# A graph network's setup: SyncE's stores and load-backs of a round, issued in the middle of the next round

## The diff under test

In each round SyncE issues the stores of the round before (weights, left-overs) and the loads that come back from the grid before it waits for the round's last one-hots, no longer behind that wait and the window loads. The load-back now also waits for `dst_used`, since VectorE may still be reading `dst_two`. The window loads and the store of the round's own grid stay behind the wait. Nothing else differs.

```diff
         def windows(i, u, known):
             q = i * 6 + u
+            if not (known and q == 0):
+                store_weights(q - 1)
+                store_left(q - 1)
+                if not (known and q == 1):
+                    sp.wait_ge(lo_used, q - 1)
+                    sp.sem_inc(sp_ran, 1)
+                    sp.wait_ge(dst_used, q - 1)
+                    sp.sem_inc(sp_ran, 1)
+                load_back(q - 1)
             sp.wait_ge(left_made, q + 1)
             sp.sem_inc(sp_ran, 1)
             sp.wait_ge(own_made, q + 1)
             sp.sem_inc(sp_ran, 1)
             if not (known and q + 2 >= WPAIRS):
                 load_windows(q + 2, u % 2)
-            if not (known and q == 0):
-                store_weights(q - 1)
-                store_left(q - 1)
-                if not (known and q == 1):
-                    sp.wait_ge(lo_used, q - 1)
-                    sp.sem_inc(sp_ran, 1)
-                load_back(q - 1)
             store_grid(q)
```

## What the kernel has to compute

```python
edge_index = jnp.stack([src, dst])
x = _layernorm(x + _L0_gnn_ref(x, ..., src, dst, edge_type_4))   # 4 gated steps, messages by edge type
x = _layernorm(x + _L1_gnn_ref(x, edge_index, ...))               # two GIN convolutions
x = _layernorm(x + _L2_gnn_ref(x, ..., edge_index))               # GCN with batch norm
x = _layernorm(x + _L3_gnn_ref(x, edge_weight, ..., src, dst))    # mean with edge weights
# each step gathers rows and sums them by target, as in
msgs = transformed[etypes, src]
a = jax.ops.segment_sum(msgs, dst, num_segments=num_nodes)
```

## The kernel as it stood

| | before |
|---|---|
| time, median of 3 runs | 8002.11 us (7992.56 to 8003.66) |
| span of the profiled execution | 8015.5 us |
| busy, whole span: VectorE / TensorE / ScalarE / GpSimd | 82% / 78% / 43% / 58% |
| 1000 to 1500 us (setup): VectorE / TensorE / ScalarE busy | 402.57 / 364.68 / 236.47 us of 500 |
| 1000 to 1500 us: granted TensorE clock, DMA share | 0.85 of full, 0.18 |
| chain that ended last: DVE / PE / DMA / SyncE's queue | 39% / 25% / 13% / 3% |

### Its profile

How to read it: one execution, slowest core, us unless ns; L and a number is a source line. 1 busy time by engine, 2 the same in 40 slices (tenths; PEclk the granted TensorE clock), 3 DMA queues, 4 the chain that set the end, 5 groups by cost and what they waited for, 6 DMA issues and landing times.

```text
span 8015.5 us, 316068 instructions
## 1 busy us (share of the span) xinstructions
PE 6233.8 (78%) x130387; PEld 5488.1 (68%) x130388; DVE 6560.7 (82%) x14038; ACT 3454.0 (43%) x9794; POOL 4638.7 (58%) x4207
## 2 busy tenths in 40 slices
PE   3777777759988888888888878876778877765888
PEld 2444444438887888788788867766667767755777
DVE  7888888858887888788788878877879988886888
ACT  1544444444444444444455544322233432225665
POOL 2444444436665666566576757667765547755554
PEclk8888888879999999999999999988889999987998
DMA  3211111138878888888888888888888888856776
GB/s 96 78 55 55 55 55 55 60 97 214 214 209 222 224 218 227 221 224 219 227 213 211 213 239 270 258 261 251 264 258 227 228 239 255 255 159 189 209 209 178
DMA packets 939886, 1525.13 MB, mean 190 GB/s; under 512 B 339529, under 2 KB 568042, under 8 KB 935581
## 3 DMA queue, kind: packets, MB, share of 16 engines
q1 hardware_dynamic: 698812, 875.20, 37.9%
q10 hardware_dynamic: 126656, 456.61, 17.0%
q0 software_dynamic: 113056, 174.29, 11.9%
HBM read 966.21 MB, written 539.36 MB: 188 GB/s over the span
## 4 chain that ended last, share of the span: by engine, by line
DVE 39%; PE 25%; DMA 13%; DVEq 8%; issue 8%; ACT 4%; SPq 3%; POOL 0%; ACTq 0%; POOLq 0%
DVE work L2199 8%; PE ps_agg L1315 8%; DMA work<-bounce_f 6%; DVE work L2193 5%; PE ps_pair L1298 4%; DVE work L2162 4%; DMA bounce_f<-work 4%; DVEq L2197 4%; DVE work L1982 2%; PE ps_turn L1198 2%; DVE work L2176 2%; PE ps_gate L1198 2%; PE ps_gate L1373 2%; PE ps_agg L1337 2%; DVE work L1974 2%
## 5 line engine op out<-in xcount | busy, mean ns | idle before, releaser
L1108 POOL DMA_INDIRECT work<-node_rows,work x3528 | 3876.4, 1099 | 2160.4 <-issue 1253.0
L1298 PE MATMUL ps_pair<-rows_now,work 128*128 128x64 bf16 x44064 | 1687.8, 197 | 342.7 <-DMA work<-src_onehots 203.8
L1315 PE MATMUL ps_agg<-work 128*128 128x64 bf16 (+1 forms) x40866 | 1517.4, 197 | 507.5 <-DVE work L2199 454.9
L1298 PEld LDWEIGHTS ps_pair<-rows_now,work 128*128 128x128 fp8e4 x44064 | 1569.2, 101 | 367.3 <-issue 355.3
L1315 PEld LDWEIGHTS ps_agg<-work 128*128 128x128 bf16 (+1 forms) x40866 | 1425.8, 100 | 571.9 <-issue 568.1
L2193 DVE TENSOR_TENSOR work<-work 128x320 f32<-128x320 f32 (+1 forms) x1862 | 1120.4, 644 | 410.6 <-DMA work<-bounce_f 408.6
L1579 ACT ACTIVATE work<-ps_pair 120x512 f32<-120x512 f32 x1632 | 955.6, 587 | 1121.9 <-PE ps_pair L1298 920.3
L2199 DVE TENSOR_TENSOR work<-work 128x320 f32<-128x320 f32 (+1 forms) x1862 | 1118.4, 644 | 82.4 <-issue 3.9
L2162 DVE TENSOR_TENSOR work<-iota_bf,dl_all 128x640 bf16<-128x640 bf16 (+1 forms) x1862 | 1113.4, 641 | 24.1 <-issue 16.3
L1337 PE MATMUL ps_agg<-work 128*128 128x64 bf16 x27048 | 1062.7, 195 | 42.2 <-issue 40.8
L1337 PEld LDWEIGHTS ps_agg<-work 128*128 128x128 bf16 x27048 | 962.4, 99 | 130.4 <-issue 50.0
(11 more groups left out here) (362 smaller groups left out, 9280.6 us busy)
## 6 DMA issues: line engine op xcount, KB each, us to landing
bounce_f<-work ACTq DMA_DIRECT2D x918, 480.0 KB
work<-bounce_f SPq DMA_DIRECT2D x882, 480.0 KB
work<-src_onehots SPq DMA_DIRECT2D x918, 256.0 KB
work<-node_rows,work POOLq DMA_INDIRECT x3528
hs<-grid_vals SPq DMA_DIRECT2D x49, 960.0 KB, 5.1
rows_now<-node_rows SPq DMA_DIRECT2D x42, 768.0 KB, 8.0
src_onehots<-work SPq DMA_DIRECT2D x17, 1536.0 KB, 7.5
work<-left_recs SPq DMA_DIRECT2D x882, 20.0 KB
```

Of the source, the lines that this page charges most:

```text
L1108: pool.indirect_dma_start(out=ring[:, at.slot6() * LB + b, 0:3 * H], out_offset=None, in_=table_of(at.p), in_offset=bass.IndirectOffsetOnA ...
L1298: last = mm(to[:, a * H:(a + 1) * H], oh[s.buf()][:, EIGHT * m + a, :], rows_now[:, s.chunk() * CHUNK + EIGHT * m + a, x * H:(x + 1) * H], ...
L1315: last = mm(acc[:, to:to + H], hot, parts[0:rows, x, b, :], start=x == 0 and (b == 0 or p < P_GIN1 and b == GB // 2), stop=False)
```

## Timing with the edit

The kernel now needs 0.76% less time.

| | before | after |
|---|---|---|
| time, median of 4 runs each | 7997.34 us (7982.81 to 8003.66) | 7936.5 us (7922.43 to 7945.57) |
| ratio, 95% interval | | 0.9924 [0.9908, 0.994] |
| profiled execution: span (its own time, where listed) | 8015.5 us | 7940.7 us (7942.48) |
| granted TensorE clock, 600 to 1500 us | 0.84 | 0.87 |

A forecast was written before the change was run, and what follows sets the result against it. The prediction took SyncE's late left-over store, holding ScalarE's copies and VectorE's L1982, to bound each setup round. Over 48 rounds, half of 113 us and half of 34 us gave 74 us saved: 7928 us, range 7888 to 7978.

The forecast's parts named there:

- The main cause: Setup rounds: stores issued in mid-round land before the round's end, so ScalarE's copies and VectorE's L1982 no longer wait for them.
- The whole wait of 2.36 us goes: VectorE's L1982 in a setup round: 2.36 us saved with rank sums of 3.10 us, about 0.7 us with 4.78 us.
- Nothing beyond this wait was in the sum: Only L1982's wait was counted; the change adds no work and the other passes are untouched.
- 48 rounds gain: Setup: the saving counted over 48 rounds, 113 us at most, 34 us if every round starts slow, 74 us taken.
- TensorE at its lower clock is what is left of the wait: Setup's rank sums: at the lower clock they take 4.78 instead of 3.10 us, leaving only about 0.7 us to gain.
- The rival: SyncE's window loads: source one-hots held 10 us longer cost some 2 us a round, about 8100 us; slower had chance 0.04.

## Looking back

### Why the prediction was right about the time, and where its steps missed

The prediction was 7928 us, range 7888 to 7978, and the kernel took 7936.5 us. The main cause is the one that it named. Before the change ScalarE could not overwrite the left-over tile until SyncE's store of the round before had landed, and SyncE issued that store only after the round's last one-hots, behind the window loads and the eight stores of weights and target rows. VectorE's rank product (L1982) waited for ScalarE behind it, 2.37 us in each round of the loop. This was shown from both sides: with the stores alone issued early the kernel took 7936.86 us, the full gain, and with only the load-backs issued early it took 7996.21 us, no gain, with ScalarE's wait for the left-over store at 6.3 us a round, 6.0 before. More than half of the gain, though, came at another wait, which the sum left out: in the 36 rounds of the setup's loop VectorE's wait for ScalarE's copy fell by 28.5 us, and its wait for TensorE's folds by 33.4 us. That the size came out near was luck: errors in the sum, listed here, partly made up for each other.

- **The whole wait of 2.36 us goes where TensorE runs at its upper clock, and some 0.7 us where it does not; half the rounds are of each kind.** The two kinds exist. In a round with rank sums of 3.10 us the wait fell to 0.03 us. But 31 of the 36 loop rounds had slow rank sums after the change, against 20 before, so the wait fell only from 85.2 to 56.7 us over these rounds, 0.79 us a round where half and half gives about 1.5 us. In seven of the slow rounds the rank sums took 5.94 us, at a granted clock of 0.50, and not the 4.78 us of the sum; there VectorE waited 2.9 us, longer than the 2.37 us before. The step that failed was to take the clock as given. It moved with the waits: before, while VectorE waited for SyncE's chain, TensorE was idle for over 2 us ahead of the folds in 30 of the 36 rounds, and in 17 these began slowly; after, it was idle there for 1.7 us at most, no round's folds began slowly or held VectorE for more than 1.1 us, and the slow stretch lay at the rank sums in more rounds.
- **Nothing beyond this wait was in the sum.** The wait for the folds, left out, fell from 65.7 to 32.3 us in the loop, 0.93 us a round, more than the 0.79 us that came off the wait in the sum. That is the same shift of the clock seen from its other end: with discarded filler matmuls in TensorE's idle places and without the change, the store's wait staying, it fell to 40.8 us. VectorE's own instructions took 8.3 us more in these rounds, 0.23 us each round, most of it in the rank product itself, which the sum did not have either; no run tested why.
- **48 rounds gain.** This step failed too: the 36 rounds of the loop gained 1.48 us each on average, 53.4 us together. The straight rounds at either end gained little, 0.6 us a round over six of the last ones, and nothing in the first six. In all but one of these twelve TensorE's slow rank sums, not the store, were already the last to arrive, and so they were in the first round of each of the loop's six passes, which together gained 2.0 us of the 53.4. Before the change the store came last in 31 of the 48 rounds. In one straight round of the kernel before, ScalarE's left-over copy could begin at 1536.15 and was done before the rank sums, for which ScalarE then waited another 0.71 us. SyncE gets through its stores faster there, 1531.32 to 1534.26 us for the issues from the first weight store to the left-over store, against 1004.77 to 1008.66 us in the loop.
- **TensorE at its lower clock is what is left of the wait.** The prediction implied this, and it was tested. With fillers (42 a round) and the change in, the clock granted over 600 to 1500 us was 0.99 instead of 0.87, the wait fell to 8.4 us in 36 rounds, and the kernel took 7874.76 us. With fillers (52 a round) and without the change the wait stayed at 80.7 us and the kernel took 7980.17 us. So before the change the store chain holds the round at either clock (30 of the 36 loop rounds without fillers, 31 with them), and after it the clock does. The Trainium skill's page "TensorE: Matmul & The Clock Gate", section "Part 1: The HAM clock gate (the "warmup" mystery)", says that the lower clock of 1.2 GHz is the default and that activity releases the 2.4 GHz; this case's traces agree: matmuls that compute nothing took the granted clock from 0.87 to 0.99, and one matmul of the rank sums took 528 ns at the most and 325 ns at the least.
- **The rival, SyncE held up by waiting for ScalarE's source one-hots before it may load windows, each round longer and the time about 8100 us.** It did not come about. SyncE does wait for them, but then still waits for the round's last one-hots, which VectorE makes, 113.4 us in 28 rounds, so that a margin of 4 us a round was left, where 7 us had been read from the kernel before. Waits of SyncE's queue after the change, 600 to 1500 us, for ScalarE and then for VectorE:

```profile
SPq L802 <- ACT work L1547: 145.7, 28, 5.7
SPq L807 <- DVE work L2069: 113.4, 28, 4.5
```

### What to carry to other kernels

An engine that issues transfers in order also orders what they release: a store whose data are ready in mid-round, put behind a wait for the round's end, held a tile that three engines shared, and moving it was worth 61 us with no work removed. Before the gain is summed, look for what arrives second at the same wait (here the rank sums, slow in most rounds) and count only the rounds in which the moved transfer really arrives last (here 31 of 48). Do not take the clock of TensorE as given: here one shorter wait moved TensorE's idle time, and its slow stretch moved from the folds (17 loop rounds to none) to the rank sums (20 to 31).

### What the runs showed of the hardware that was not expected

A higher mean clock was not by itself worth anything here. The first fillers, 26 discarded matmuls a round, raised the clock granted over 600 to 1500 us from 0.87 to 0.94 with the rounds unchanged (1515.4 against 1518.1 us), because TensorE was idle for 2.78 us right ahead of the rank sums, the matmuls that VectorE waits for, and those still took 4.52 us. Twelve more fillers behind the left-overs and four ahead of the folds closed that gap to about 0.8 to 1.0 us in most rounds, the rank sums took 3.10 us in 31 of 36 loop rounds, and the 48 rounds fell to 1455.8 us. Work that computes nothing made them 62 us shorter, as much again as the change itself (56.5 us).
